# Two pauses in GpSimd's gathers: a lookahead of two experts for four in a top-k expert layer

**Profiler page.** The page is one execution under the profiler, slowest core; times in us unless marked ns, Lnnn a source line. Parts: engine busy times, 40 slices in busy tenths (PEclk is TensorE's granted clock), DMA queues, the critical chain, the costliest instruction groups (busy, mean ns, idle before and its releaser), DMA issues. The chain is left out here.

```text
span 1235.7 us, 23385 instructions
## 1 busy us (share of the span) xinstructions
PE 1060.9 (86%) x7548; PEld 939.9 (76%) x7550; DVE 830.3 (67%) x2691; ACT 678.9 (55%) x1749; POOL 733.6 (59%) x1188
## 2 busy tenths in 40 slices
PE   5689999999999999999999999999993357787752
PEld 4569888988989988999898899888882135666541
DVE  5356777787777867787787778777765877764210
ACT  0346756756675666667566666756653545533220
POOL 6366675677467647746754774444443036788884
PEclk9999999999999999999999999999997568998885
DMA  3010001100001001100100110000001003444432
GB/s 106 18 35 24 23 21 33 28 27 20 21 25 35 26 13 39 36 14 25 35 25 10 44 33 16 12 10 21 11 10 56 24 24 69 74 78 92 81 65 22
DMA packets 49086, 42.64 MB, mean 35 GB/s; under 512 B 6729, under 2 KB 44489, under 8 KB 48841
## 3 DMA queue, kind: packets, MB, share of 16 engines
q0 software_dynamic: 18432, 22.04, 9.5%
q1 hardware_dynamic: 30536, 19.13, 5.1%
HBM read 27.51 MB, written 13.63 MB: 33 GB/s over the span
## 5 line engine op out<-in xcount | busy, mean ns | idle before, releaser
L657 PE MATMUL mixed<-v,pT 128*128 128x131 f32 x2560 | 318.2, 275 | 3.6 <-DVE o L920 3.2
L657 PEld LDWEIGHTS mixed<-v,pT 128*128 128x128 f32 x2560 | 300.9, 190 | 5.0 <-issue 4.4
L913 DVE TENSOR_REDUCE neg_max<-scores 128x1 f32<-128x1024 f32 (+1 forms) x192 | 198.9, 1036 | 50.0 <-PE scores L444 50.0
L1150 POOL DMA_INDIRECT gram<-in_emb,ids x192 | 190.1, 990 | 63.7 <-issue 52.0
L1078 ACT ACTIVATE probs<-scores,neg_max 128x1024 f32<-128x1024 f32 (+1 forms) x192 | 186.2, 970 | 38.8 <-DVE neg_max L913 38.4
L1087 ACT ACTIVATE pT<-turned 128x512 f32<-128x512 f32 x219 | 130.0, 593 | 73.6 <-PE turned L638 72.7
L1201 POOL TENSOR_TENSOR zb<-row,gate 128x384 f32<-128x384 f32 x64 | 54.5, 851 | 144.2 <-DVE gate L948 143.9
L638 PE MATMUL turned<-con,probs 128*128 128x128 f32 x876 | 126.3, 274 | 7.7 <-ACT probs L1078 3.5
L1975 POOL DMA_INDIRECT out_h<-yw,slots x64 | 102.2, 1596 | 35.4 <-issue 16.8
L638 PEld LDWEIGHTS turned<-con,probs 128*128 128x128 f32 x876 | 101.3, 141 | 22.4 <-ACT probs L1078 9.1
L1966 POOL DMA_INDIRECT xg<-token_table,slots x64 | 64.8, 1013 | 72.6 <-DVE slots L1804 53.7
(11 more groups left out here) (350 smaller groups left out, 2539.9 us busy)
## 6 DMA issues: line engine op xcount, KB each, us to landing
wd<-in_w_down SPq DMA_DIRECT2D x32, 171.0 KB
token_table<-w SPq DMA_DIRECT2D x16, 320.0 KB, 2.4
out_h<-h SPq DMA_DIRECT2D x16, 256.0 KB, 2.3
gram<-in_emb,ids POOLq DMA_INDIRECT x192, 2.6
wu<-in_w_up SPq DMA_DIRECT2D x8, 170.5 KB, 4.1
w<-in_weights SPq DMA_DIRECT2D x1, 1174.0 KB, 7.4
xg<-token_table,slots POOLq DMA_INDIRECT x64, 3.1
out_h<-yw,slots POOLq DMA_INDIRECT x64
```

The lines of the kernel that those rows point to most:

```text
L657: last = pe.matmul(mixed[:, 0:C + 3], pT[:, n % 2, j * P:(j + 1) * P], vals[:, 0:C + 3], start=(j == 0), stop=(last_half and j == half * 4 ...
L913: dve.tensor_reduce(neg_max[:, n % 4:n % 4 + 1], scores[:, (n % 2) * S:(n % 2) * S + width], AX_X, ALU.max, negate=True).then_inc(maxed, 1)
L1150: pool.indirect_dma_start(gram[:, t % 4, g, :], None, emb[g], bass.IndirectOffsetOnAxis(ap=ids[:, s, t, g:g + 1], axis=0)).then_inc(gather ...
```

**Starting point.**

- time, median of 3 runs: 1240.12 us (1238.79 to 1241.29)
- the profiled execution: its own time: 1237.51 us
- its span: 1235.7 us
- busy over the span: PE 86%, PEld 76%, DVE 67%, ACT 55%, POOL 59%
- gathers `xg`, L1966: 64, mean 1013 ns on GpSimd
- scatters `out_h`, L1975: 64, mean 1596 ns on GpSimd
- first gather to last scatter issued: 1006.25 to 1228.72 us

**Reference program.**

```python
k = min(int(bs * C_CAP) // E, bs)                 # 8192 tokens, E = 32 experts: k = 256
Sm = jax.nn.softmax(xf @ W_router + b_router, axis=-1)
G_ek, idx_ek = jax.lax.top_k(Sm.T, k)
tokens = xf[idx_ek]
...
up = jnp.einsum('gjkh,ghf->gjkf', tok_g, W_up) + b_up[:, None, None, :]
...                                               # silu, W_down, times G_ek, scatter-add into the tokens' rows
```

**Change tried.** The gathers of experts 4 and later are taken from an iterator, one expert per iteration, and none is taken in iterations 1 and 4. So expert 4's gathers are issued in iteration 0, those of 5 and 6 in iterations 2 and 3, and from iteration 5 on those of expert e+2 in iteration e.

```diff
+import itertools
...
     EB, XB = GROUP, 8
     AHEAD = 4
+    PAUSES = (1, 4)
...
         for e in range(AHEAD):
             gather(e)
+        later = iter(range(AHEAD, NE))
         for e in range(NE):
-            if e + AHEAD < NE:
-                gather(e + AHEAD)
+            if e not in PAUSES:
+                for nxt in itertools.islice(later, 1):
+                    gather(nxt)
             scatter(e)
         pool.wait_ge(added, NE * 32)
```

**Effect.** Change in run time: +1.1%.

| | us |
|---|---|
| before, median of 10 runs | 1239.67 (1238.79 to 1243.13) |
| changed kernel, median of 9 runs | 1253.52 (1250.24 to 1257.19) |
| ratio, 95% interval | 1.011 [1.0093, 1.0126] |
| changed kernel, profiled execution: its own time, its span | 1250.72, 1248.9 |

The change costs 13.9 us. The forecast was 1247.1 us with a range up to 1251.5: the direction was right, the size half of what was measured, and the measured time lies above the range. The profiled execution is one of the faster ones of a kernel whose times spread over 7 us: against the profiled execution of before it shows 13.2 us of the loss.

The account below looks back on a forecast made before the run. GpSimd's queue was taken to bound the kernel from expert 7's scatter to the end. Tail 2.1, expert 7's late gathers 2.0, expert 11's 1.7 and later slips 1.2 summed to 7.0 us, so 1247.1 us, range 1242.5 to 1251.5.

Parts of the forecast that it names:

- The pauses free nothing: Iterations 1 and 4: GpSimd waits for yw there anyway, so taking the gathers out gains no time.
- The tail costs 2.1 us: Last experts on GpSimd: two more pay 6.48 us in place of 5.44 as gathers move behind expert 7's scatter, +2.1 us.
- Expert 7's transpose slips 1.4 us and its scatter 2.0: Counting rounds: expert 7's gathers land at 1060.6 us, its transpose ran at 1059.14; down(7) and its scatter slip, +2.0 us.
- Expert 11's transpose lands 2.6 us late and moves expert 10's scatter by 1.7 more: Expert 11's gathers land at 1088.7 us, its transpose ran at 1086.08; passes through yw, less some slack, estimated +1.7 us.
- Later some iterations slip, 1.2 us in all: Later loop: landings up to 4.5 us and slower matmuls after TensorE's waits make some iterations slip, estimated 1.2 us.
- The strongest other way: Slack on TensorE and VectorE swallows late landings, only the tail's 2.1 us stays: 1242.2 us; within 0.2% had chance 0.10.

**Why the prediction was wrong in its size.**

**The main cause.** With gathers two experts ahead, many pairs land when TensorE already stands at their transpose, and the down that is next on TensorE belongs to the scatter that is next on GpSimd, so nothing is left to take up a delay. Counted from 1030 us, TensorE waited for a gather 18 times, 43.3 us in all (8 times and 21.4 us before), and behind ten of these waits down ran 2.27 to 2.93 us in place of about 1.58. The kernel before could afford such a down: its down(24) took 2.62 us and ended 13.1 us ahead of the scatter. The cause was shown by a kernel whose GpSimd order was that of the change but whose transposes read rows gathered two experts earlier: 1239.27 us, ratio to before 0.9996 [0.9985, 1.0007], against 1253.52 us for the change. The clock's part was shown by filler matmuls (12 each, whose result nobody reads) in the waits: with them the change costs 6.3 us (1247.23 against 1240.97 for the kernel before with the same filler) in place of 13.9.

**The pauses free nothing, since GpSimd waits in iterations 1 and 4 anyway: held.** GpSimd waited there for yw before, and it did after; the scatters of experts 1 to 5 started within 0.2 us of before, counted from the first gather.

**The tail costs 2.1 us, since two more experts pay for gathers: right on GpSimd, not in the time.** From expert 27's scatter to expert 31's it took 23.8 us in place of 21.8, which is 2.0 us. But from the last expert's first scatter to the end it then took 8.7 in place of 10.4 us. The other kernels whose last gathers ran two experts ahead also showed 8.7 to 8.8 us there, and those at three or four 10.4 to 10.6. What shortens it stays open.

**Expert 7's transpose slips 1.4 us and its scatter 2.0: the mechanism held, the size did not.** The transpose waited 1.53 us for the gather, as reckoned. Behind that wait down(6) took 2.77 us where it had taken 1.58, and expert 7's scatter started 3.2 us late.

**Expert 11's transpose lands 2.6 us late and moves expert 10's scatter by 1.7 more: too small.** The transpose that waited was expert 10's, 1.91 us. Behind it down(9) took 2.91 us for 1.58 and up(10) 2.88 for 1.53, so expert 11's transpose came 7.5 us late with no wait for its gather at all. Expert 10's scatter was 7.0 us late, where the forecast had 2.0 + 1.7 = 3.7. The durations of down(9) and up(10) alone are 1.33 + 1.35 = 2.7 us of the 3.3 that were missing.

**Later some iterations slip, 1.2 us in all: this is the step that failed most.** From expert 10 to expert 27 it was 7.3 us. The forecast named late landings and slower matmuls, but left them room of up to 2 us ahead of the scatter's turn and reckoned with few that go beyond it. From expert 16's transpose on the rows of the changed kernel show that one of the two alone was taken up, and both together were not:

- Late transpose, full clock: the transpose of expert 17 started 5.3 us behind the first issue of its pair, down took 1.50 us, and the scatter kept its turn.
- Early transpose, half clock: the transpose of expert 24 started 4.35 us behind the first issue, down took 2.77 us, and the scatter kept its turn within 0.1 us.
- Both: the transposes of experts 18, 21 and 25 started 5.0, 5.2 and 5.9 us behind the first issue, down took 2.93, 2.77 and 2.77 us, and the scatters of experts 17, 20 and 24 fell back by 1.7, 0.9 and 1.5 us. With the 1.8 us at expert 12's scatter, behind a wait of 2.97 us and a down of 2.46, that is 5.9 of the 7.3 us.

The transpose of expert 17, with its wait, and down(16) behind it:

```profile
1137.56 0.44 PE L1601 MATMUL scores<-con,xg 128*128 128x128 f32 x2 [3.06 <-DMA xg<-token_table,slots]
1137.84 1.50 PE L1631 MATMUL mixed<-wd,hid 114*128 114x128 f32 x12
```

**The strongest other way, that slack swallows the late landings, is true of three experts ahead and not of two.** With the pause at expert 1 alone the kernel took 1240.02 us, ratio 0.9999 [0.9986, 1.0012]. With both pauses moved to experts 10 and 12, where the threshold search is over, the change cost 4.8 us (1243.99 us): the part lost in the search's rounds, where TensorE and VectorE wait on each other, went.

The Trainium skill, TensorE: Matmul & The Clock Gate, section "Loop structure matters more than you think", sets a loop with a long DMA wait ahead of every matmul against one with dense matmuls, and says that in the first the engine goes cold. The trace agrees in part: a granted clock of 1.00 at 1157.8 us and of 0.50 at 1164.9 us, behind a stretch in which TensorE was busy 1.22 of 4.6 us; but behind a wait of 3.06 us ahead of expert 17's transpose down ran at full speed (1.50 us).

The Trainium skill, DMA: Bandwidth & Descriptors, section "Rules for kernel authors", advises to issue a DMA early and wait for it late, so that its fixed cost is hidden. The runs agree, and bound it for this loop: gathers issued three experts ahead are early enough (1240.02 us), two are not (1253.52 us).

**What to carry to other kernels.**

In this loop a prefetch distance was enough or not enough: four and three experts cost the same, two cost 13.9 us. Reckon the whole chain from the issue of the load to the next thing its issuer has to do, with the slowest landing and with the matmuls at half clock together, since here most downs at half clock stood behind a wait for the load. To tell a late load from a load that costs by itself, keep the issue order and let the consumer read older data: one run settles it.

**What the runs showed of the hardware that was not expected.**

- The length of a wait alone did not tell whether the clock fell. In the changed kernel a wait of 1.53 us on TensorE was followed by a down at about half speed (2.77 us for 1.58), and one of 3.06 us was not (1.50 us). In the kernel with filler a wait of 0.21 us behind 12 small matmuls was not (1.58 us), and one of 2.71 us was (2.87 us).
- The same filler raised the granted clock of the kernel before from 0.88 to 0.97 between 1100 and 1208 us and did not make it faster (ratio 1.0008 [0.9994, 1.0023]), as its TensorE has slack there. The stretch of the kernel before with filler:

```profile
1100.00:1208.00 108.00, 93.67 (x694) 77.86 (x694) 34.01 (x138) 32.40 (x102) 87.25 (x67) 0.97 0.46 81
```

- The same stretch of the kernel before:

```profile
1100.00:1208.00 108.00, 78.67 (x467) 63.18 (x469) 33.54 (x136) 30.62 (x99) 86.76 (x66) 0.88 0.45 79
```
